# Splitting a sort key in 256 high and 196 low parts instead of 128 and 392

### What is the reference?

```python
A, B = (edge_index[0], edge_index[1])                      # src, dst
ssum = jax.ops.segment_sum(score, A, num_segments=n)       # layer 0: needs the edges by src
...
neigh = jax.ops.segment_sum(m, dst, num_segments=n_nodes)  # layers 1 to 3: by dst
```

### Which lines change?

A key is split at 196 instead of 392, so its high part has up to 256 values. The high one-hot has 256 columns and the low one 196. The running table, 128 rows by 392 columns, holds high parts 0 to 127 in its left half and 128 to 255 in its right half. Every matmul on it becomes two, one per half; the lookups of both halves add up in one bank of 196 columns.

```diff
-LO = 392
+LO = 196
+HALVES = 2
+HI = P * HALVES
...
-        self.nc.tensor.matmul(self.count[:], self.hot_hi[:, u, :], self.hot_lo[:, u, :], start=False, stop=False,
-                              skip_group_check=True).then_inc(self.counted, 1)
+        add_counts(self.nc, self.count, self.hot_hi[:, u, :], self.hot_lo[:, u, :]).then_inc(self.counted, 1)
...
-        nc.vector.tensor_tensor_scan(self.scan[:], self.onesf[:], self.count[:], 0.0, ALU.mult, ALU.add).then_inc(self.chain, 1)
+        count = self.count[:].rearrange("p (b l) -> p b l", b=HALVES)
+        for b in range(HALVES):
+            last = nc.vector.tensor_tensor_scan(self.scan[:, b, :], self.onesf[:, b, :], count[:, b, :], 0.0, ALU.mult, ALU.add)
+        last.then_inc(self.chain, 1)
...
-        self.nc.tensor.matmul(self.psT[0][:, 0:1], self.k.strict[:], self.rowtot[:], start=True, stop=True).then_inc(self.offsets, 1)
+        self.nc.tensor.matmul(self.psT[0][:, 0:HALVES], self.k.strict[:], self.rowtot[:], start=True, stop=False, skip_group_check=True)
+        self.nc.tensor.matmul(self.psT[0][:, 1:HALVES], self.k.ones[:], self.rowtot[:, 0:1], start=False, stop=True,
+                              skip_group_check=True).then_inc(self.offsets, 1)
+
+
+def add_counts(nc, count, high, low):
+
+    for b in range(HALVES):
+        last = nc.tensor.matmul(count[:, b * LO:(b + 1) * LO], high[:, b * P:(b + 1) * P], low, start=False, stop=False,
+                                skip_group_check=True)
+    return last
...
-    nc.vector.tensor_scalar(high, hold.iota[:, 0:P], hold.high[:, bass.ds(t, 1)], None, ALU.is_equal)
-    return nc.vector.tensor_scalar(low, hold.iota[:], hold.low[:, bass.ds(t, 1)], None, ALU.is_equal)
+    nc.vector.tensor_scalar(high, hold.iota[:], hold.high[:, bass.ds(t, 1)], None, ALU.is_equal)
+    return nc.vector.tensor_scalar(low, hold.iota[:, 0:LO], hold.low[:, bass.ds(t, 1)], None, ALU.is_equal)
...
-        nc.tensor.transpose(self.psH[q][:], self.hot_hi[:, w, :], self.k.ident16[:]).then_inc(self.hotT_ps, 1)
+        for b in range(HALVES):
+            last = nc.tensor.transpose(self.psH[q][:, b * P:(b + 1) * P], self.hot_hi[:, w, b * P:(b + 1) * P], self.k.ident16[:])
+        last.then_inc(self.hotT_ps, 1)
...
-        self.nc.tensor.matmul(self.look[q][:], self.hotT[:, w, :], self.table[:, w, :], start=True, stop=True).then_inc(self.looked, 1)
+        for b in range(HALVES):
+            last = self.nc.tensor.matmul(self.look[q][:], self.hotT[:, w, b * P:(b + 1) * P], self.table[:, w, b * LO:(b + 1) * LO],
+                                         start=b == 0, stop=b == HALVES - 1)
+        last.then_inc(self.looked, 1)
```

More of the change, by code:

```diff
@@ L58, in __init__ @@
         self.EP = self.T * P
-        assert self.EP > self.tiles * P and n_nodes + 1 <= P * LO
+        assert self.EP > self.tiles * P and n_nodes + 1 <= HI * LO
 def after(eng, sem, value):
@@ L210, in __init__ @@
         self.recs = sb("recs", [P, 2 * P, REC])
-        self.iota = sb("iota", [P, LO], F16)
-        self.starts = sb("starts", [P, LO])
+        self.iota = sb("iota", [P, HI], F16)
+        self.starts = sb("starts", [P, HALVES * LO])
 class KeyCounts:
@@ L224, in __init__ @@
         self.raw, self.asf = st.sb("raw", [P, 2, 2, P], I32), st.sb("asf", [P, 5, 2, P])
-        self.iota_i, self.ids = st.sb("iota_i", [P, LO], I32), st.sb("ids", [P, 2 * P], I32)
+        self.iota_i, self.ids = st.sb("iota_i", [P, HI], I32), st.sb("ids", [P, 2 * P], I32)
         self.pad = st.sb("pad", [P, (s.EP // P - s.tiles) * REC])
[L227 to L230, removed]
+        self.hot_hi, self.hot_lo = st.sb("hot_hi", [P, R, HI], BF16), st.sb("hot_lo", [P, R, LO], BF16)
+        self.zeros = st.sb("zeros", [P, HALVES * LO], BF16)
+        self.scan, self.onesf, self.less = (st.sb(x, [P, HALVES, LO]) for x in ("scan", "onesf", "less"))
+        self.rowtot = st.sb("rowtot", [P, HALVES])
         self.psT = [st.ps(f"psT{i}", [P, 2 * P]) for i in range(2)]
-        self.count = st.ps("count", [P, LO])
+        self.count = st.ps("count", [P, HALVES * LO])
         (self.loaded, self.cleared, self.chain, self.split, self.turned, self.taken, self.iotas, self.hot, self.counted,
@@ L269, in pool_clear @@
         pool.memset(self.onesf[:], 1.0).then_inc(self.iotas, 1)
-        pool.iota(self.iota_i[:], [[1, LO]], base=0, channel_multiplier=0).then_inc(self.iotas, 1)
+        pool.iota(self.iota_i[:], [[1, HI]], base=0, channel_multiplier=0).then_inc(self.iotas, 1)
         pool.iota(self.ids[:], [[P, 2 * P]], base=0, channel_multiplier=1).then_inc(self.iotas, 1)
@@ L321, in dve_starts @@
         dve.wait_ge(self.counted, self.s.tiles)
-        nc.vector.tensor_tensor_scan(self.scan[:], self.onesf[:], self.count[:], 0.0, ALU.mult, ALU.add).then_inc(self.chain, 1)
+        count = self.count[:].rearrange("p (b l) -> p b l", b=HALVES)
+        for b in range(HALVES):
+            last = nc.vector.tensor_tensor_scan(self.scan[:, b, :], self.onesf[:, b, :], count[:, b, :], 0.0, ALU.mult, ALU.add)
+        last.then_inc(self.chain, 1)
         dve.wait_ge(self.chain, 8)
-        nc.vector.tensor_copy(self.rowtot[:], self.scan[:, LO - 1:LO]).then_inc(self.totals, 1)
@@ L325, in dve_starts @@
-        nc.vector.tensor_tensor(self.less[:], self.scan[:], self.count[:], ALU.subtract).then_inc(self.chain, 1)
+        nc.vector.tensor_copy(self.rowtot[:], self.scan[:, :, LO - 1]).then_inc(self.totals, 1)
+        nc.vector.tensor_tensor(self.less[:], self.scan[:], count, ALU.subtract).then_inc(self.chain, 1)
         dve.wait_ge(self.offsets, 1)
         dve.wait_ge(self.chain, 9)
-        nc.vector.tensor_scalar(self.hold.starts[:], self.less[:], self.psT[0][:, 0:1], None, ALU.add).then_inc(self.started, 1)
+        for b in range(HALVES):
+            last = nc.vector.tensor_scalar(self.hold.starts[:, b * LO:(b + 1) * LO], self.less[:, b, :], self.psT[0][:, b:b + 1], None, ALU.add)
@@ L330, in pe_starts @@
+        last.then_inc(self.started, 1)
     def pe_starts(self, pe):
         pe.wait_ge(self.totals, 1)
-        self.nc.tensor.matmul(self.psT[0][:, 0:1], self.k.strict[:], self.rowtot[:], start=True, stop=True).then_inc(self.offsets, 1)
+        self.nc.tensor.matmul(self.psT[0][:, 0:HALVES], self.k.strict[:], self.rowtot[:], start=True, stop=False, skip_group_check=True)
+        self.nc.tensor.matmul(self.psT[0][:, 1:HALVES], self.k.ones[:], self.rowtot[:, 0:1], start=False, stop=True,
+                              skip_group_check=True).then_inc(self.offsets, 1)
@@ L345, in __init__ @@
         self.nc, self.k, self.s, self.hold, self.key, self.rec = nc, k, s, hold, key, rec
-        self.hot_hi, self.hot_lo = st.sb("hot_hi", [P, R, P], BF16), st.sb("hot_lo", [P, R, LO], BF16)
-        self.table, self.hotT = st.sb("table", [P, R, LO]), st.sb("hotT", [P, R, P])
+        self.hot_hi, self.hot_lo = st.sb("hot_hi", [P, R, HI], BF16), st.sb("hot_lo", [P, R, LO], BF16)
+        self.table, self.hotT = st.sb("table", [P, R, HALVES * LO]), st.sb("hotT", [P, R, HI])
         self.keys, self.last_keys = st.sb("keys", [P, R, 2 * P], I32), st.sb("last_keys", [P, 2 * P], I32)
@@ L351, in __init__ @@
         self.place = st.sb("place", [P, s.tiles], U32)
-        self.count = st.ps("count", [P, LO])
+        self.count = st.ps("count", [P, HALVES * LO])
         self.look = [st.ps(f"look{i}", [P, LO]) for i in range(2)]
-        self.psH = [st.ps(f"psH{i}", [P, P], BF16) for i in range(2)]
+        self.psH = [st.ps(f"psH{i}", [P, HI], BF16) for i in range(2)]
         (self.blank, self.hot, self.updated, self.hotT_ps, self.copied, self.hotT_sb, self.ranked, self.looked, self.placed,
@@ L427, in pe_update @@
         after(pe, self.hotT_sb, t - 1)
-        nc.tensor.transpose(self.psH[q][:], self.hot_hi[:, w, :], self.k.ident16[:]).then_inc(self.hotT_ps, 1)
+        for b in range(HALVES):
+            last = nc.tensor.transpose(self.psH[q][:, b * P:(b + 1) * P], self.hot_hi[:, w, b * P:(b + 1) * P], self.k.ident16[:])
+        last.then_inc(self.hotT_ps, 1)
         pe.wait_ge(self.copied, t + 1)
-        nc.tensor.matmul(self.count[:], self.hot_hi[:, w, :], self.hot_lo[:, w, :], start=False, stop=False,
-                         skip_group_check=True).then_inc(self.updated, 1)
+        add_counts(nc, self.count, self.hot_hi[:, w, :], self.hot_lo[:, w, :]).then_inc(self.updated, 1)
     def pe_look(self, pe, c, u, q):
```

### What does the profiler show before the change?

How to read it: one execution, slowest core, us unless ns; L and a number is a source line. 1 busy time by engine, 2 the same in 40 slices (tenths; PEclk the granted TensorE clock), 3 DMA queues, 4 the chain that set the end, 5 groups by cost and what they waited for, 6 DMA issues and landing times. The chain is left out here.

```text
span 5675.7 us, 89789 instructions
## 1 busy us (share of the span) xinstructions
PE 3624.1 (64%) x16661; PEld 2233.7 (39%) x16673; DVE 4018.4 (71%) x15372; ACT 3023.4 (53%) x8931; POOL 2944.0 (52%) x2843
## 2 busy tenths in 40 slices
PE   8977533999998878999933477766400005347764
PEld 5623201999995433444421355543200001114342
DVE  7789765999997982222277677778578877848763
ACT  7815300555554544554477555555356655559752
POOL 0017676566664553222200377647777755467477
PEclk9989855999999999999955699988655556569996
DMA  7802111000004763333388788876322224332122
GB/s 267 278 19 48 40 50 43 30 30 31 30 30 106 196 168 86 92 93 90 94 291 293 260 285 279 282 236 191 125 76 76 77 69 136 99 112 68 47 81 68
DMA packets 515400, 705.30 MB, mean 124 GB/s; under 512 B 129144, under 2 KB 289066, under 8 KB 515220
## 3 DMA queue, kind: packets, MB, share of 16 engines
q1 hardware_dynamic: 422676, 555.57, 31.1%
q0 software_dynamic: 92544, 147.98, 9.2%
HBM read 389.30 MB, written 329.33 MB: 127 GB/s over the span
## 5 line engine op out<-in xcount | busy, mean ns | idle before, releaser
L1394 POOL DMA_INDIRECT edge_from_rows<-normed_stream,edge_twice x200 | 209.2, 1046 | 492.0 <-DVE edge_twice L1665 385.0
L1378 DVE SCALAR_TENSOR_TENSOR mlp_u<-mlp_psU,mlp_b,mlp_t 128x512 f32<-128x512 f32 x98 | 73.5, 750 | 532.8 <-PE mlp_psU L1345 532.8
L1363 ACT ACTIVATE mlp_g<-mlp_psG,mlp_b 128x512 f32<-128x512 f32 x392 | 269.5, 687 | 332.4 <-PE mlp_psG L1339 331.9
L1394 POOL DMA_INDIRECT mlp_attr_rows<-in_edge_attr,dst_edge x200 | 199.3, 996 | 468.9 <-DMA attr_sorted<-mlp_attr_rows 429.4
L1010 POOL DMA_INDIRECT attend_hs<-normed,attend_gidx x200 | 282.1, 1411 | 220.0 <-ACT attend_gidx L1092 187.6
L1158 PE MATMUL attend_psM<-ident,attend_prod 128*128 128x128 f32 x3200 | 390.1, 275 | 0.8 <-DVE attend_prod L1080 0.8
L1158 PEld LDWEIGHTS attend_psM<-ident,attend_prod 128*128 128x128 f32 x3200 | 382.8, 192 | 3.7 <-DVE attend_prod L1080 1.4
L2486 PE MATMUL fold_psF<-dst_through,ones 128*128 128x1 f32 x2 | 0.6, 348 | 582.8 <-PEq L141 582.8
L1339 PE MATMUL mlp_psG<-mlp_t,mlp_w 128*128 128x512 f32 x784 | 354.7, 595 | 13.9 <-ACT mlp_t L1357 13.9
L1345 PE MATMUL mlp_psU<-mlp_g,mlp_w 128*128 128x512 f32 x784 | 352.3, 592 | 0.0
L1401 POOL DMA_INDIRECT out<-fold_y,dst_last x200 | 198.5, 993 | 220.8 <-ACT fold_y L2454 164.3
(11 more groups left out here) (578 smaller groups left out, 12720.6 us busy)
## 6 DMA issues: line engine op xcount, KB each, us to landing
normed_stream<-norm_xh SPq DMA_DIRECT2D x98, 512.0 KB, 2.9
edge_xh<-normed_stream SPq DMA_DIRECT2D x196, 256.0 KB
norm_xin<-in_x SPq DMA_DIRECT2D x194, 256.0 KB, 2.9
own_rows<-edge_rows SPq DMA_DIRECT2D x50, 512.0 KB
update_xh<-own_rows SPq DMA_DIRECT2D x50, 512.0 KB, 3.9
normed<-norm_h SPq DMA_DIRECT2D x98, 256.0 KB, 2.6
attended<-norm_y SPq DMA_DIRECT2D x98, 256.0 KB, 2.7
moments_y<-attended SPq DMA_DIRECT2D x98, 256.0 KB
```

What stands on the lines that cost most here:

```text
L1363: nc.scalar.activation(g[:, u % 2, m, :], psG[m][:], ACT.Gelu, bias=b1[:, m:m + 1]).then_inc(G_sb, 1)
L1394: pool.indirect_dma_start(out=dst, out_offset=None, in_=table, in_offset=bass.IndirectOffsetOnAxis(ap=idx, axis=0), bounds_check=bound, oo ...
```

### How fast was the old version?

| | us |
|---|---|
| median of 3 runs | 5688.95 (5684.14 to 5696.76) |
| the profiled execution's own time | 5677.78 |
| its span | 5675.7 |
| TensorE busy in the span | 3624.1 |
| VectorE busy | 4018.4 |
| ScalarE busy | 3023.4 |
| GpSimd busy | 2944.0 |

### Faster or slower?

New time over old: 0.9889, so faster.

The changed kernel takes 5623.93 us (median of 4, 5621.45 to 5634.12) against 5687.53 us for the kernel before beside it: a ratio of 0.9889, 95% interval 0.9872 to 0.9906, or about 64 us less. The stages are therefore compared one by one, from first to last scatter. The tile views of the two kernels give them; an entry lists the count, min/median/max ns, and the first and last start in us.

What follows compares the result with a forecast made beforehand. The prediction took VectorE to set the pace before, then TensorE in the moments stage, with GpSimd close in placing. Gains of 27, 13 and 3 us gave 5689 - 43 = 5646 us, 8 times in 10 between 5618 and 5672.

Steps and rivals of the forecast that it cites:

- That VectorE paces the moments stage: Moments stage, before the change: VectorE busy 37.25 of 40 us, GpSimd's scatters waiting 104.5 us for its places.
- The product's saving: VectorE's product of looked-up row and low one-hot, 392 to 196 columns: 0.16 to 0.2 us less a tile.
- That TensorE would become the moments stage's limit: Moments stage: TensorE gains an estimated 0.4 us on 2.74 a pair, about 3.15, leaving a gain of about 27 us.
- the prediction's own 0.4 us a pair off VectorE: VectorE's time per pair of edge tiles falls by about 0.4 us, from 3.4 to about 3.0.
- That GpSimd's own pace would cap the placing stage: First sort's placing: GpSimd's pace is close, so 10 to 45 us can go; 13 counted after TensorE's longer chain.
- The counting of the first sort: First sort's counting, bounded by VectorE: one-hots 0.02 us shorter for each of 196 tiles, about 3 us gained.
- The counting of the second sort: Second sort's counting: hidden behind GpSimd's gathers, so no gain counted.
- The rival: Both stages: split lookups and weight loads lengthen the path 0.7 us a pair, VectorE waits, near 5715 us; slower 0.05.
- the 1 us for the added scans: Each sort gets two more scans and an extra matmul, forecast to cost 1 us.
- The pace of 3.46 us a pair: Moments stage before the change: GpSimd's scatters of rec_dst take 339.2 us over 98 pairs of edge tiles.
- the likeliest case: Whole kernel: 5646 us; faster by over 0.2% given 0.90, within 0.2% 0.05.
- the moments term: Moments stage: 0.28 us a pair over 98 pairs, about 27 us gained.

### Why was the prediction right, and where it was wrong?

**The main cause.** The gain comes mostly from VectorE's product of the looked-up row with the low one-hot, which runs over 196 columns instead of 392: 357 instead of 559 ns for each of 196 tiles, in both sorts. With that product alone put back to 392 elements the time rose from 0.9889 to 0.9958 of the kernel before, and the moments scatters from 288.9 to 320.8 us of the 326.8 before. That is 0.69 of the 1.11% gained. The other 0.42% were not taken apart by runs of their own; in the moments stage the two one-hots account for about 4 us of it.

**That VectorE paces the moments stage: right.** Before, it was busy 37.25 of 40 us there while GpSimd waited for its places 104.5 us. With the low one-hot alone put back to 392 columns, 8.6 us of VectorE's time, the stage grew by 8.8 us, so VectorE paces it after the change too.

**The product's saving, 0.16 to 0.2 us a tile: right at its upper end, 0.202.** The lower end came from a slope between two instructions with different sources (346 ns for 128 columns, 559 for 392). The two lengths of the product itself give 202 ns for 196 columns, 1.03 ns a column. The Trainium skill, "VectorE: DVE Perf Modes", in the section "Mode 1× (REGULAR) — the baseline", says that this mode, which fp32 and PSUM operands fall back to, gives one result a cycle; the page's "Specifications" put the clock at 0.96 GHz, from which 204 ns for 196 columns is an estimate. The trace agrees with 202.

**That TensorE would become the moments stage's limit at 3.15 us a pair: wrong, and this is the step that failed.** The prediction added an estimate of 0.4 us to TensorE's 2.74 us a pair for the second transposes, the split matmuls and their weight loads; no row stood behind the 0.4. With that work alone added to the kernel before, TensorE's busy time rose by 0.8%, about 0.02 us a pair, and the time did not move (ratio 1.0000). So the stage came down to VectorE's own 2.91 us a pair and gained 37.9 us, not 27. Without the TensorE term, the prediction's own 0.4 us a pair off VectorE would have given 39. The Trainium skill, "TensorE: Matmul & The Clock Gate", in the section "Step-by-step: what each phase is for", says that weight loads are pulled ahead of matmuls in flight when their row groups don't conflict or they go to the background weight buffer, so that the next tile's weights load while this one's matmul runs. The traces agree: loads went from 16.26 to 26.11 us in 40, matmuls from 32.21 to 32.56, and the two together are more than the 40. That TensorE is next in line, close by, holds: with VectorE's statistics cut to 64 of 512 columns, which takes 45 us off VectorE, the stage gained only 9.7 us; TensorE then ran almost without a break at 2.76 us a pair in the stretch looked at, and elsewhere in the stage waited 10.7 us for loads of its tile.

**That GpSimd's own pace would cap the placing stage: right; that 13 us counted met 15.6 measured is in part luck.** VectorE got 21.5 us faster from first to last place; the scatters then ran back to back at 2.55 us a pair, and the last started 9.2 us after VectorE's last place. The prediction read "issue" time as GpSimd's own, took the other sort's 39.5 us of it as the floor, and so allowed up to 45 us of gain. But the gap of 0.30 us ahead of each of 196 scatters is 59 us by itself, and what lay above it before, 0.17 us a pair, was a wait for VectorE. What lay between 13 and 45 us the prediction left to TensorE's longer path to the looked-up row. VectorE's idle time ahead of the product did rise from 1.8 to 13.0 us, 3.1 of which the profile puts down to that path, but it was GpSimd that ended last.

**The counting of the first sort, 3 us: right, 2.3 measured.** The high one-hot grew by 39 ns and the low one shrank by 44, so nearly nothing was left. The counting of the second sort stayed hidden, as forecast: the gathers that cover it spread over 262.4 us (679.6 to 942.0) against 263.6.

**The rival, that a longer path from one-hot to looked-up row would make the kernel slower, near 5715 us: did not happen.** That path's added work, alone in the kernel before, left the placing scatters at 271.3 us against 271.2.

**The sum.** The terms forecast for moments, placing and counting were 27 + 13 + 3 us; in the profiles they are 37.9 + 15.6 + 2.3. Two slips in the forecast are small: 3.4 less 3.15 us a pair is 0.25 and not the 0.28 that gave 27 us, and the 1 us for the added scans was left out of the sum of 43 (from the last low one-hot of the first counting to the first place it was 11.3 us instead of 11.1). The pace of 3.46 us a pair also counted idle time ahead of the first scatter; from first to last scatter it was 3.35. The time, 5623.93 us, lies inside the range of 5618 to 5672 and 22 us below the likeliest case, 5646; half of that is the moments term.

### What carries over to other kernels?

Where VectorE paces a loop, look for an operand whose free size can be traded against matmul work: here half the columns of one product were bought with twice as many lookups, counts, transposes and weight loads, and TensorE's busy time hardly moved. With only that work added, from 1800 to 2040 us, the lookups and counts, which stream the same columns in twice as many matmuls, were busy 121.6 and 47.4 us instead of 125.8 and 47.0; the transposes of the high one-hot, which stream twice the columns, 39.6 instead of 31.4. So here the columns set the price of an added matmul, not their number, with the weight loads hidden behind other matmuls. And count the gain up to the next engine in line: in the placing stage GpSimd took 6 of VectorE's 21.5 us, and in the moments stage only 0.15 us a pair is left before TensorE.

### What did the runs show of the hardware?

- 98 more matmuls and weight loads in 40 us (239 matmuls against 141) raised TensorE's busy time by 0.35 us.
- GpSimd's scatters back to back took 0.97 to 1.04 us each with 0.30 us between them, 2.55 us for two (placing stage after, 501 to 506 us).
- VectorE's high one-hot of 256 columns is longer when it runs into the later part of a GpSimd scatter. In the placing stage after (400 to 640 us) the 85 that started 0.4 to 0.7 us after a scatter's start took 438 ns on average and ended 1.02 to 1.08 us after that start; the 93 that started in a scatter's first 0.3 us, or more than 0.8 us after its start, took 275 ns. In the counting stage, where GpSimd doesn't scatter, it took 280 ns, and in the moments stage, where only 2 of 162 started in those 0.3 us (1800 to 2040 us), 284 ns. With the low one-hot alone put back to 392 columns, 49 in the placing stage started 0.4 to 0.7 us after a scatter's start and took 412 ns, the 119 of the other kind 282. The Trainium skill, "GPSIMD Engine Reference", section "Key points", says that GpSimd shares its SBUF interfaces with VectorE, with contention when VectorE's instruction is in a 2-port perf mode or has two SBUF inputs. No run here took the scatters away from beside that instruction, so the cause was not tested.
